# Moving the low half of the context from VectorE to GpSimd in an attention and feed-forward kernel

### Which function is being tuned?

```python
x = x + xattn(layernorm(x), ctx_512, Wq, w_kc_q, w_kc_kv, W_qr, W_kr, Wo)
x = x + ffn(layernorm(x), ...)

def xattn(hidden_q, kv_c, ...):
    q_hk = (hidden_q @ Wq.T).reshape(b, s, H, K)
    q_big = einsum('bshk,hkq->bshq', q_hk, w_kc_q)
    kv_rope = kv_c * cos + rotate_half(kv_c) * sin
    q_r = einsum('bshq,hqr->bhsr', q_big, W_qr)
    k_r = einsum('bld,hdr->bhlr', kv_rope, W_kr)
    attn = softmax(einsum('bhsr,bhlr->bhsl', q_r, k_r))
    ctx_c = einsum('bhsl,bld->bhsd', attn, kv_rope)
    ctx_lat = einsum('bhsd,hkd->bshk', ctx_c, w_kc_kv)
    return ctx_lat.reshape(b, s, H * K) @ Wo.T
```

### What does the change do?

The subtraction that forms the context's low half leaves VectorE's queue, where it stood at tile 10 of each step, and is issued by GpSimd behind its low half of tiles 7 and 8, ahead of a piece of the key preparation where that slot has one. The very last pair has its own form (`ctx_low_last`), which stays on VectorE.

```diff
+CTX_LOW_AFTER = 8
...
+            def ctx_low(g):
+
+                pool.wait_ge(ct_copied, g + 1)
+                pool.tensor_tensor(ctx_hl[:, 1, :], ctx_m[:, :, :, :].rearrange("p s h d -> p (s h d)"), ctx_hl[:, 0, :],
+                                  ALU.subtract).then_inc(ct_low, 1)
+
...
                         make_low(pool, ts, lo_p)
+                        if t == CTX_LOW_AFTER and not (first(n) and p == 0):
+                            ctx_low(n * NP + p - 1)
                         if not last(n) and (p, t) in KEY_SLOTS:
                             keys(n + 1, 1 - par, KEY_SLOTS[p, t])
...
-            def ctx_low(g):
-
-                dve.wait_ge(ct_copied, g + 1)
-                dve.tensor_tensor(ctx_hl[:, 1, :], ctx_m[:, :, :, :].rearrange("p s h d -> p (s h d)"), ctx_hl[:, 0, :],
-                                  ALU.subtract).then_inc(ct_low, 1)
-
...
-                        if t == KT - EARLY and started:
-                            ctx_low(g - 1)
```

### What did one profiled run look like?

The page is one execution under the profiler, slowest core; times in us unless marked ns, Lnnn a source line. Parts: engine busy times, 40 slices in busy tenths (PEclk is TensorE's granted clock), DMA queues, the critical chain, the costliest instruction groups (busy, mean ns, idle before and its releaser), DMA issues.

```text
span 1058.2 us, 33892 instructions
## 1 busy us (share of the span) xinstructions
PE 978.0 (92%) x14398; PEld 622.0 (59%) x14398; DVE 899.4 (85%) x1168; ACT 665.1 (63%) x1259; POOL 806.2 (76%) x534
## 2 busy tenths in 40 slices
PE   5679999999999999999999999999999999998461
PEld 3435666666666666666666666666666666666340
DVE  7579899798979889898979897998989897888558
ACT  2546776576657766576657665776657665766323
POOL 0349988797888978897879788897889786877713
PEclk9979999999999999999999999999999999999555
DMA  9321111011111111011101111111111130100002
GB/s 338 125 59 27 38 33 42 22 37 28 43 24 27 32 33 42 20 37 33 42 22 37 27 42 26 27 32 33 43 19 37 33 107 22 27 20 12 1 1 80
DMA packets 78100, 45.81 MB, mean 43 GB/s; under 512 B 42423, under 2 KB 74486, under 8 KB 77502
## 3 DMA queue, kind: packets, MB, share of 16 engines
q1 hardware_dynamic: 67262, 37.10, 13.5%
q10 hardware_dynamic: 10688, 6.56, 2.2%
HBM read 17.27 MB, written 2.10 MB: 18 GB/s over the span
## 4 chain that ended last, share of the span: by engine, by line
PE 82%; DVE 8%; DMA 3%; ACT 2%; issue 2%; ACTq 1%; SPq 1%; DVEq 0%
PE ps_s L845 16%; PE ps_s L846 15%; PE ps_o L760 9%; PE ps_m L702 9%; PE ps_o L763 9%; PE ps_o L770 9%; PE ps_x L690 4%; PE ps_x L787 3%; DVE mx L1041 1%; DMA plo_all<-wkr_t_dram 1%; PE ps_x L723 1%; PE ps_x L816 1%; ACT big L537 1%; ACTq L496 1%; DVE xnt L1148 1%
## 5 line engine op out<-in xcount | busy, mean ns | idle before, releaser
L229 POOL TENSOR_TENSOR plo_all<-big 128x1024 f16<-128x1024 f32 x320 | 614.7, 1935 | 171.1 <-ACT big L537 169.0
L537 ACT ACTIVATE big<-ps_s 128x512 f32<-128x512 f32 x768 | 450.5, 596 | 258.7 <-PE ps_s L846 223.1
L1041 DVE TENSOR_REDUCE mx<-ps_m 128x2 f32<-128x1024 f32 x384 | 451.8, 1215 | 61.7 <-PE ps_m L702 58.7
L845 PE MATMUL ps_s<-qq,k_hl 128*128 128x512 f16 (+1 forms) x832 | 317.0, 381 | 4.6 <-ACT big L537 4.2
L846 PE MATMUL ps_s<-qq,k_hx 128*128 128x512 f16 (+1 forms) x832 | 316.1, 380 | 0.0
L760 PEld LDWEIGHTS ps_o<-k,big 128*128 128x128 bf16 x3072 | 180.9, 98 | 131.1 <-issue 23.3
L770 PE MATMUL ps_o<-k,plo_all 128*128 128x65 f16 x3072 | 218.3, 193 | 1.6 <-DVE plo_all L229 0.8
L760 PE MATMUL ps_o<-k,big 128*128 128x65 f16 x3072 | 219.0, 193 | 0.2 <-DVE ctx_m L1070 0.2
L763 PE MATMUL ps_o<-k,big 128*128 128x64 f16 x3072 | 219.1, 193 | 0.0
L229 DVE TENSOR_TENSOR plo_all<-big 128x512 f16<-128x512 f32 x128 | 160.4, 1253 | 0.8 <-ACT big L537 0.8
L770 PEld LDWEIGHTS ps_o<-k,plo_all 128*128 128x128 f16 x3072 | 144.6, 97 | 1.8 <-DVE plo_all L229 0.9
(11 more groups left out here) (186 smaller groups left out, 915.6 us busy)
## 6 DMA issues: line engine op xcount, KB each, us to landing
qq<-q_hi SPq DMA_DIRECT2D x128, 32.0 KB, 1.9
qq<-q_hi ACTq DMA_DIRECT2D x128, 32.0 KB, 1.9
qq<-q_lo SPq DMA_DIRECT2D x128, 32.0 KB, 1.9
tables<-kv_dram SPq DMA_DIRECT2D x8, 384.0 KB
xs<-x_dram SPq DMA_DIRECT2D x4, 512.0 KB, 12.9
big<-wq_dram SPq DMA_DIRECT2D x1, 2048.0 KB, 14.6
big<-wo_t_dram SPq DMA_DIRECT2D x1, 2048.0 KB, 18.3
tables<-d_w_dram SPq DMA_DIRECT2D x2, 1024.0 KB, 6.5
```

The source lines that it names most:

```text
L229: eng.tensor_tensor(lo[0:r, c], p[0:r, c], hi[0:r, :], ALU.subtract).then_inc(done, 1)
L537: act.activation(probs(t)[0:r, :], ps_s[0:r, (p * KT + t) % 2, :], ACT.Exp, scale=1.0 / SC).then_inc(p_done, 1)
L845: pe.matmul(ps_s[0:r, j % 2, :], k_hl[par][:, c], qq[p % 4][:, 0, :], start=True, stop=False)
L1041: dve.tensor_reduce(mx[:, u_:v_ + 1:v_ - u_], ps_m[:, i:i + 2, :], AX.X, ALU.max).then_inc(mx_read, 1)
```

### What were the times without the change?

| | |
|---|---|
| time, median of 3 runs | 1059.85 us (1059.14 to 1061.44) |
| profiled execution, its own time | 1060.04 us |
| its span | 1058.2 us |
| TensorE matmul busy | 978.0 us, 92% |
| VectorE busy | 899.4 us, 85% |
| GpSimd busy | 806.2 us, 76% |
| ScalarE busy | 665.1 us, 63% |
| granted TensorE clock, mean | 0.955 |

### What did the forecast say?

It took TensorE to bound the kernel where the change acts, and summed 1059.85 us minus 0 to 0.5 for VectorE's relief, plus 0 to 0.5 for GpSimd's load, to 1059.7 us, range 1057.8 to 1062.3.

### Faster or slower?

New time over old: 1.0026, so close to no change.

The changed kernel took 1062.31 us (median of 8, 1061.7 to 1064.19) beside 1060.02 us for the kernel before (1058.73 to 1061.44): ratio 1.0026, interval 1.0016 to 1.0037. It is slower by 2.3 us, 0.01 us beyond the upper edge of my range and on the side I gave 0.18. The profiled execution of the changed kernel took 1061.7 us, that of the kernel before 1060.04.

What follows compares the result with a forecast made beforehand.

Steps and rivals of the forecast that it cites:

- the side I gave 0.18: Whole kernel: slower by over 0.2%, chance 0.18; within 0.2% had 0.72 and faster by over 0.2% had 0.10.
- TensorE bounds the stretch: Between 150 and 950 us: TensorE busy 796.45 of 800 us, its 3.55 us idle being all any relief could return.
- the relief is worth little: VectorE, 63 pair steps: loses one instruction each, some 100 us of slack, none on TensorE's path; gain 0 to 0.5 us.
- the direct consumer: Crowded fourth step: GpSimd's low half of tiles 9 and 10 ends at 575.4 to 576.0, TensorE wants it about 576.0.
- 0.6 to 0.9 us for the operation: GpSimd, each step: estimated length of the moved subtraction, from a 128x256 product of 0.91 us.
- that just fits: Crowded fourth step: GpSimd's later low half of tiles 9 and 10 still reaches TensorE by about 576.0 us.
- The sum: Whole kernel: 1059.85 us minus 0 to 0.5, plus 0 to 0.5, given as 1059.7 us.
- gap of 1.24 us before 579.58: GpSimd behind the crowded step: idle time there and after in which its backlog was to be paid off.
- The strongest way to the other side: Fourth step's tail, seven batches: crowded step doesn't fit, TensorE waits 0.5 us or more; 3.5 us, 1063.3 us; slower side 0.18.

### Why was the prediction wrong?

I forecast no change, 1059.7 us (1057.8 to 1062.3), and measured 1062.31 us beside 1060.02, ratio 1.0026 (1.0016 to 1.0037).

The kernel's main part is 64 pair steps (8 batches of 8), each of 13 tiles of keys. VectorE and GpSimd share the work of forming low halves: of the probabilities, of the queries, of the context. In the first five pair steps of a batch GpSimd also prepares keys; the fourth is the fullest.

**The main cause.** The moved instruction makes GpSimd's queue later, and GpSimd's queue sets when VectorE's work gets through. In the fourth pair step of the fifth batch GpSimd is busy 13.54 of 13.62 us, before and after. VectorE's subtractions with both inputs in SBUF have to find a place between GpSimd's, and the moved instruction (0.67 us, up to 1.13) closed the gap in which VectorE's low half of tile 2 of the probabilities used to get in. In the fifth pair step that went from 1.90 to 2.88 us, and the queries' low half and the division of the context behind it came later: from the exponential of tile 3 to the queries' low half it was 3.19 us where it had been 2.30. TensorE then waited for the queries' DMA (0.58 us, in the one batch where that DMA also took 3.7 us to land and not 1.8 to 2.5) and for the division (0.50 us in four batches). That is 1.08 us of the 3.10 by which the main part was longer in the two profiled executions. Another 1.05 us are GpSimd's lateness elsewhere: 0.45 us in the first batch, where ScalarE waits for a piece of the keys, and 0.60 us in the last pair step.

With the queries' low half put ahead of tile 2's on VectorE, outside the third pair step, the ratio to the kernel before went from 1.0026 to 1.0008 (0.9999 to 1.0017), and 1.86 of the 3.10 us of the traces were gone, though GpSimd still did all that it does in the changed kernel. Not all of that need be what the change had cost, since the kernel before was not run with this order.

**The price on either engine.** With the subtraction left out everywhere the kernel took 0.9989 of its time before (1057.72 us, 0.998 to 0.9997). So on VectorE 63 of them had cost about 1.2 us, though each lasted 1.65 us, and on GpSimd the same 63 cost 1.0037, about 3.9 us, at 0.67 us each. The shorter instruction costs more; by how many times is not sharp, as the 1.2 us may be 0.3 to 2.1. Whether its price depends on where it stands, as the traces suggest, the times alone don't settle: with it on GpSimd in the third to fifth pair steps of each batch only (24 of 63) the ratio was 1.0015, in the others only (39 of 63) 1.0008, and each interval also holds a price by the number of instructions.

**Right: TensorE bounds the stretch and the relief is worth little.** TensorE was busy 796.45 of 800 us, and leaving the subtraction out altogether brought 1.2 us. I had said 0 to 0.5, because I saw nothing of it on TensorE's path; but without it VectorE's other operations also ran sooner (the queries' low half of the fifth step 1.97 us after the exponential instead of 2.30).

**Right: the direct consumer.** I asked whether GpSimd's low half of tiles 9 and 10 would still be in time in the crowded fourth step, expected it 1.2 to 1.8 us later, at 575.4 to 576.0, with TensorE needing it at about 576.0, and said that it just fits. It ended at 575.15 in a trace that runs 0.78 us ahead there, thus 575.93, and TensorE's next product with a low half started 0.08 us later, without a wait. My 0.6 to 0.9 us for the operation held for most (0.67), and not for the 1.12 us of the crowded step.

**Wrong: "that just fits" was asked of one consumer only.** This is the step that failed. The sum counted GpSimd's backlog as paid off in the gap of 1.24 us before 579.58, at a cost of 0 to 0.5 us. That gap was in use: VectorE's low half of tile 2 (577.15 to 578.90 before) got through in it. Without the gap it took up to 3.03 us, and what stood behind it in VectorE's queue made TensorE wait for 1.08 us in all, where the sum had at most 0.5. The rows to look at were VectorE's, not GpSimd's. That the same 128x512 subtraction lasts 0.67 us in one step and 1.93 in another was in the trace of the kernel before, and I used the collision only to price what VectorE would be freed of.

The Trainium skill states the collision in SBUF — State Buffer, section Who interferes with whom: a VectorE instruction with two SBUF inputs contends with a GpSimd instruction that reads SBUF. This case's traces agree: the subtraction with two SBUF inputs took 0.67 to 3.03 us, while the queries' low half, with one input in PSUM, took 0.41 to 0.43 us in all 64 steps before and after.

**The strongest way to the other side** that I named was that the fourth pair step doesn't fit and TensorE waits 0.5 us at its tail in each of seven batches, 3.5 us in all. Its sign was right, and its place nearly so (a wait came one step on). Its mechanism, GpSimd too late for TensorE, did not happen there, and the pattern was another: in the two profiles the fifth step's wait for the queries' DMA was there in one batch, and the division's 0.13 us in four. That its total lies near the 3.10 us of the traces is chance. The sum had a slip as well: its two terms, 0 to 0.5 each way, centre on 1059.85 us and not on 1059.7.

**Also not in the sum:** the 0.45 us in the first batch, where ScalarE waits for a key piece that stands behind the moved instruction, and the 0.60 us in the last pair step, where VectorE and GpSimd meet at another moment. Both stayed in every kernel in which GpSimd had the subtraction in the first steps of the first batch and late in the last; neither came when GpSimd had it in the third to fifth pair steps alone.

**Open:** the waits for the queries' DMA where its issue was no later than before: 0.69 us at the start of the last batch (0 before, 0.28 to 1.15 in the other kernels with the subtraction on GpSimd) and 0.43 us in the third batch. There the DMA itself landed later. At the start of the last batch the traces fit a later weight load beside it as well as a spread of landings; with GpSimd forming the low half in the third to fifth pair steps alone the load was as early as before and TensorE still waited 0.49 us, so a later load can't be all of it.

### What carries over to other kernels?

Before work is moved to an engine for its average slack, its slack in the fullest step has to be read, and for every consumer. One of them is the other engine whose instructions only get through in the gaps of the first. A gap in one queue can be the time of another queue's work. What an instruction costs isn't its duration: here 63 of 1.65 us on VectorE cost some 1.2 us and 63 of 0.67 us on GpSimd some 3.9. And where a small DMA lands after 1.9 us in most steps and after 3.7 in a few, an operation ahead of it that has become later shows only in those few.

### What did the runs show of the hardware that was not expected?

A VectorE subtraction can lose to more than the one GpSimd instruction that is running. In the changed kernel VectorE's low half of tile 2 in the fifth pair step of the fifth batch started, by the profile, at 576.37 us, while GpSimd was in an instruction that ended at 576.97; it ended only at 579.37, after the next GpSimd instruction of 1.89 us had run as well, though alone it takes 0.67 us. The two GpSimd instructions that followed took 1.89 and 2.32 us (4.19 together, where an undisturbed pair takes 3.75), so GpSimd paid 0.44 us too. In the fifth pair step the length was 2.98 to 3.03 us in four of the inner batches and 2.49 and 2.74 in two.
